# A fused transformer block with modulated norms: six dummy matrix products taken out, and the steps of four engine queues put in another order

## The edit

The six dummy products of the identity (`warm`) are taken out, and the lists of calls of PE, ACT, DVE and POOL get another order, with the two orders of shared banks (`TRANSPOSES`, `PRODUCTS`) that follow from it. No other instruction is added, removed or changed. The diff, cut to the lists' first parts, in which DVE, PE and POOL differ most:

```diff
-TRANSPOSES = ("n0 n1 n2 r n3 w n4 n5 q0 q1 d n6 n7 q2 b q3 f0 f1 q4 q5 f2 f3 q6 q7 f4 f5 f6 f7").split()
+TRANSPOSES = ("n0 w n1 n2 n3 r n4 n5 q0 q1 n6 d n7 b q2 q3 f0 q4 f1 q5 f2 q6 f3 q7 f4 f5 f6 f7").split()
-PRODUCTS = ("i0 i1 i2 wd i3 k0 m0 a0 a1 k1 q0 m1 a2 k2 wu a3 m2 k3 m3 a4 a5 a6 a7").split()
+PRODUCTS = ("i0 wd i1 i2 i3 k0 m0 a0 a1 k1 q0 m1 wu a2 k2 a3 m2 k3 a4 m3 a5 a6 a7").split()
...
 # DVE
             modulation2()
             gates()
+            stats1(4)
             save_ca()
+            mix0a()
+            phi(0)
             save_wp(2)
-            phi(0)
-            stats1(4)
+            product_low(0)
+            mix0b()
             phi(1)
-            product_low(0)
             save_wp(3)
+            mix1a()
+            product_low(1)
+            save_kv(0)
             phi(2)
-            save_kv(0)
-            product_low(1)
             divisors(0)
             divide(0)
             divisors(1)
             divide(1)
-            mix0a()
             phi(3)
             attention_out(0)
             product_top(1, r_dn)
             stats2(0)
             attention_out(1)
-            mix0b()
+            mix1b()
             save_kv(1)
-            mix1a()
             phi(4)
+            product_top(0, r_up)
+            divisors(2)
             stats2(1)
-            divisors(2)
-            mix1b()
...
 # PE
-            def warm(n):
-                if n == 0:
-                    pe.wait_ge(id_ready, 1)
-                for i in range((2, 3, 1)[n]):
-                    pe.matmul(bank[3][:, 0:P], ident[:, :], ident[:, :], start=True, stop=True)
...
             c_transpose()
-            warm(0)
-            warm(1)
             modulation1()
-            biases()
             w_transposes()
             input_weights(0)
+            modulation2()
+            biases()
+            transposes1(0)
+            wd_transpose()
+            input_weights(1)
+            first_transposes()
             ca_rows()
-            transposes1(0)
+            qk_product(0, 0)
             transposes1(1)
-            input_weights(1)
-            warm(2)
-            qk_product(0, 0)
             qk_product(0, 1)
-            modulation2()
+            transposes1(2)
+            transposes1(3)
+            input_weights(2)
             qk_product(1, 0)
-            input_weights(2)
-            transposes1(2)
-            wd_transpose()
+            spread_low(0)
+            rows_transpose()
...
 # POOL
+            bias_one()
             silu_copies()
-            bias_one()
             input_scale(1)
-            input_scale(2)
             scale1(0)
-            input_scale(3)
             scale1(1)
             scale1(2)
             scale1(3)
+            input_scale(2)
+            input_scale(3)
             columns()
             attention_diagonal()
+            scale1(4)
             scale_r(0)
             scale_r(1)
             divisor(0)
             divisor(1)
-            scale1(4)
```

More of the change, by code:

```diff
@@ L563, in _ @@
             add_beta(2)
+            scale2(0)
             scale_r(3)
-            scale2(0)
             divisor(2)
@@ L568, in _ @@
             gated(0)
+            mix1(0, q1)
             scale2(1)
-            mix1(0, q1)
             mix1(1, q2)
             mixed1()
+            scale3(0)
             mix0(0, q1)
             mix0(1, q2)
-            scale3(0)
+            divisor(4)
             gated(1)
             mixed0()
-            scale_r(4)
+            scale2(2)
             gate_w_down(0)
             scale3(1)
-            divisor(4)
+            gated(2)
+            scale2(3)
             divisor(5)
-            scale2(2)
+            scale_r(4)
+            scale3(2)
             add_beta(3)
-            scale2(3)
-            gated(2)
+            divisor(6)
+            divisor(7)
             gated(3)
-            divisor(6)
-            scale3(2)
+            scale2(4)
+            scale_r(5)
+            gate_w_down(1)
             scale3(3)
-            scale_r(5)
             add_beta(4)
-            divisor(7)
-            scale_r(6)
[L595 to L601, removed]
+            gated(4)
+            scale2(5)
+            add_beta(5)
+            gated(5)
+            scale3(4)
+            scale_r(6)
             scale3(5)
@@ L604, in _ @@
             add_beta(6)
-            add_beta(7)
             scale2(6)
             gate_w_down(2)
+            gated(6)
             scale2(7)
-            gated(6)
+            scale3(6)
             gated(7)
-            scale3(6)
+            add_beta(7)
             scale3(7)
@@ L744, in _ @@
             tanh_c()
-            save_biases()
             save_wT()
             norm1(0, 2)
+            save_biases()
             norm1(1, 2)
+            save_wdT()
             save_n1T(0)
+            norm1(2, 0)
+            save_first()
+            norm1(3, 0)
             save_n1T(1)
-            norm1(2, 0)
             clamp(0, 0)
@@ L754, in _ @@
             exps(0)
-            norm1(3, 0)
             save_n1T(2)
             clamp(1, 0)
+            norm1(4, 0)
             clamp(1, 1)
             exps(1)
+            norm1(5, 0)
+            save_n1T(3)
             clamp(2, 0)
-            save_wdT()
+            clamp(2, 1)
             save_rows()
-            clamp(2, 1)
+            save_g(0)
             exps(2)
[L765 to L769, removed]
+            save_n1T(4)
+            norm1(6, 0)
+            save_n1T(5)
             clamp(3, 0)
             clamp(3, 1)
-            save_n1T(4)
             exps(3)
-            save_n1T(5)
             save_m(0)
             save_qT(0)
-            norm1(6, 0)
             save_qT(1)
+            clamp(4, 0)
+            clamp(4, 1)
             norm1(7, 0)
-            clamp(4, 0)
             save_g(1)
-            clamp(4, 1)
             exps(4)
+            save_n1T(6)
             save_rT()
+            clamp(5, 0)
             norm2(0)
-            save_n1T(6)
-            clamp(5, 0)
+            save_q0()
             clamp(5, 1)
+            save_n1T(7)
+            save_up_bias()
+            save_m(1)
             exps(5)
-            save_q0()
-            save_n1T(7)
+            clamp(6, 0)
+            save_qT(2)
             norm2(1)
-            save_m(1)
-            clamp(6, 0)
+            save_w_up()
             clamp(6, 1)
-            save_qT(2)
             exps(6)
             save_g(2)
+            save_qT(3)
             clamp(7, 0)
+            norm3(0)
             clamp(7, 1)
-            save_up_bias()
             exps(7)
             gelu_table()
-            norm3(0)
-            save_qT(3)
-            save_w_up()
             save_h3T(0)
+            save_g(3)
             gelu(0, 0)
             gelu(0, 1)
-            norm3(1)
+            save_m(2)
+            norm2(2)
             gelu(0, 2)
             gelu(0, 3)
-            save_g(3)
+            norm3(1)
+            save_qT(4)
             save_h3T(1)
-            save_m(2)
-            norm2(2)
             norm2(3)
-            save_qT(4)
-            save_m(3)
             gelu(1, 0)
@@ L822, in _ @@
             gelu(1, 2)
+            norm3(2)
             gelu(1, 3)
             save_qT(5)
-            norm3(2)
-            norm3(3)
             save_h3T(2)
-            save_h3T(3)
+            save_m(3)
             gelu(2, 0)
@@ L832, in _ @@
             norm2(4)
+            norm3(3)
+            gelu(2, 3)
+            save_qT(6)
+            save_h3T(3)
             norm2(5)
-            save_qT(6)
-            save_qT(7)
-            gelu(2, 3)
             gelu(3, 0)
             gelu(3, 1)
+            save_qT(7)
+            norm3(4)
             gelu(3, 2)
-            norm3(4)
             gelu(3, 3)
@@ L843, in _ @@
             save_h3T(4)
-            save_h3T(5)
             gelu(4, 0)
+            norm2(6)
             gelu(4, 1)
             gelu(4, 2)
-            norm2(6)
+            save_h3T(5)
+            gelu(4, 3)
             norm2(7)
-            gelu(4, 3)
             gelu(5, 0)
             gelu(5, 1)
+            norm3(6)
             gelu(5, 2)
             gelu(5, 3)
-            norm3(6)
+            save_h3T(6)
             norm3(7)
-            save_h3T(6)
             gelu(6, 0)
@@ L1109, in _ @@
             attention_out(1)
-            mix0b()
+            mix1b()
             save_kv(1)
-            mix1a()
             phi(4)
+            product_top(0, r_up)
+            divisors(2)
             stats2(1)
-            divisors(2)
-            mix1b()
+            divisors(3)
+            divide(2)
+            up_bias_sum()
+            divide(3)
             phi(5)
-            divide(2)
-            product_top(0, r_up)
             residual(0)
+            attention_out(2)
             phi(6)
-            divisors(3)
-            attention_out(2)
-            divide(3)
             save_kv(2)
+            attention_out(3)
             phi(7)
+            stats2(2)
```

(146 more changed lines are left out.)

## The computation

```python
mod = (silu(c) @ wmod).reshape(4, 6, 1, 128)
sa, ca, ga, sb, cb, gb = (mod[:, i] for i in range(6))      # ga, gb: kept away from zero, |g| >= 0.25
# attention: linear, 16 heads of 8 channels, elu(.) + 1 as feature map, bidirectional
h = layernorm(x) * (1 + ca) + sa
q, k, v = elu(h @ Wq.T + bq) + 1, elu(h @ Wk.T + bk) + 1, h @ Wv.T + bv      # by heads
kv  = einsum('nshd,nshm->nhmd', k, v)
z   = 1 / einsum('nlhd,nhd->nlh', q, k.sum(axis=1) + 1e-6)
ctx = einsum('nlhd,nhmd,nlh->nlhm', q, kv, z)
x = x + ga * (layernorm(ctx @ Wd.T + bd + h) * gamma + beta)
# feed-forward: 128 -> 512, nine butterfly stages, gelu, nine butterfly stages, 512 -> 128
h = layernorm(x) * (1 + cb) + sb
h = gelu(butterfly(h @ W_exp + b_exp, up_weights) + up_bias)
x = x + gb * (butterfly(h, down_weights) @ W_con + b_con + down_bias)
```

## The kernel as it stood

| | before |
|---|---|
| median of 3 runs | 146.71 us (145.63 to 148.31) |
| profiled execution, its own time | 145.96 us |
| profiled execution, span | 144.1 us |
| busy: PE, DVE, ACT, POOL | 130.4, 102.1, 97.2, 98.0 us |
| chain that ended last: PE, DVE, ACT | 73%, 15%, 6% |

### Its profile

One profiled execution on the slowest core, in us unless ns is written; L12 is line 12 of the kernel. 1 busy time (PEld: TensorE's weight loads), 2 busy tenths in 40 slices (PEclk: granted clock), 3 DMA queues, 4 the chain that ended last, 5 costly groups with the idle time before them and its releaser, 6 DMA issues.

```text
span 144.1 us, 2517 instructions
## 1 busy us (share of the span) xinstructions
PE 130.4 (91%) x756; PEld 101.1 (70%) x756; DVE 102.1 (71%) x343; ACT 97.2 (67%) x194; POOL 98.0 (68%) x143
## 2 busy tenths in 40 slices
PE   3989989998659399997999999999999999999991
PEld 3659868895555178986759769649697387847880
DVE  4879699589999998889899797886919476100101
ACT  4056985979927534969598797779585988564130
POOL 7785775489928733999899889998896978200000
PEclk9999999999999956999999999999999999999999
DMA  4777002250000000000000100100022000120011
GB/s 141 242 276 190 14 11 80 65 162 2 0 5 0 0 0 2 0 0 5 0 0 0 73 5 0 73 2 0 2 74 76 0 0 0 73 77 0 18 55 73
DMA packets 7324, 6.46 MB, mean 45 GB/s; under 512 B 2654, under 2 KB 4876, under 8 KB 7312
## 3 DMA queue, kind: packets, MB, share of 16 engines
q1 hardware_dynamic: 7160, 6.18, 13.3%
q10 hardware_dynamic: 152, 0.13, 0.3%
HBM read 4.21 MB, written 2.11 MB: 44 GB/s over the span
## 4 chain that ended last, share of the span: by engine, by line
PE 73%; DVE 15%; ACT 6%; issue 3%; DMA 1%; DVEq 0%; ACTq 0%
PE bank L1325 21%; PE bank L1307 19%; PE bank L1187 7%; PE bank L1287 3%; DVE f L1059 3%; PE bank L1295 3%; PE bank L1231 2%; PE bank L1252 2%; DVE wmod_s L1043 2%; DVE qk L897 2%; PE bank L1199 2%; PE bank L1335 2%; PE bank L1321 2%; ACT e L644 1%; PE bank L1176 1%
## 5 line engine op out<-in xcount | busy, mean ns | idle before, releaser
L1325 PEld LDWEIGHTS bank<-w_down_g,act 128*128 128x128 f32 x256 | 30.3, 192 | 4.2 <-issue 4.0
L1325 PE MATMUL bank<-w_down_g,act 128*128 128x128 f32 x256 | 32.2, 278 | 0.0
L694 ACT ACTIVATE act<-bank,b_up 128x512 f32<-128x512 f32 x32 | 21.3, 686 | 13.6 <-PE bank L1307 13.4
L1307 PE MATMUL bank<-h3T,w_up 128*128 128x512 f32 x64 | 29.5, 593 | 0.0
L968 DVE TENSOR_TENSOR x<-bank,x 128x512 f32<-128x512 f32 x8 | 5.5, 689 | 22.3 <-PE bank L1325 22.3
L1307 PEld LDWEIGHTS bank<-h3T,w_up 128*128 128x128 f32 x64 | 11.2, 191 | 9.6 <-issue 9.1
L1187 PE MATMUL bank<-wp,hT 128*128 128x256 f32 x48 | 14.0, 431 | 2.8 <-DVE qk L897 2.8
L638 ACT ACTIVATE e<-bank,one 128x512 f32<-128x512 f32 x16 | 10.6, 683 | 7.1 <-PE bank L1187 7.1
L663 ACT ACTIVATE nh<-hs,nb,rs 128x128 f32<-128x128 f32 x32 | 13.2, 484 | 1.0 <-POOL nb L458 0.9
L415 POOL TENSOR_TENSOR n<-n,rep 128x512 f32<-128x512 f32 x8 | 10.2, 1272 | 5.3 <-PE bank L1199 5.3
L675 ACT ACTIVATE n<-x,nb,rs 128x128 f32<-128x128 f32 x32 | 13.0, 481 | 0.8 <-POOL nb L466 0.7
(11 more groups left out here) (155 smaller groups left out, 268.2 us busy)
## 6 DMA issues: line engine op xcount, KB each, us to landing
x<-L_attn_input_tensor_dram SPq DMA_DIRECT2D x8, 256.0 KB, 4.7
out_dram<-x SPq DMA_DIRECT2D x8, 256.0 KB, 2.0
rep<-rows_dram SPq DMA_DIRECT2D x4, 192.0 KB, 3.4
wmod_s<-in_L_wmod_dram SPq DMA_DIRECT2D x1, 256.0 KB, 3.0
q<-in_L_ffn_W_exp_dram SPq DMA_DIRECT2D x1, 256.0 KB, 3.1
wcon_s<-in_L_ffn_W_con_dram SPq DMA_DIRECT2D x1, 256.0 KB, 2.8
wmod_s<-in_L_wmod_dram ACTq DMA_DIRECT2D x1, 128.0 KB, 2.7
q<-in_L_attn_Wq_dram SPq DMA_DIRECT2D x1, 64.0 KB, 2.5
```

Of the source, the lines that this page charges most:

```text
L694: sc_e.activation(act[:, g % 2, c, :], bank[2 + u % 3][:, :], ACT.Gelu, bias=b_up[:, c:c + 1]).then_inc(gelu_done, 1)
L1307: pe.matmul(bank[2 + u % 3][:, :], w_up[:, c, :], h3T[:, g % 2, :], start=True, stop=True).then_inc(up_mm, 1)
L1325: ins = pe.matmul(to[:, t * P:(t + 1) * P], act[:, g % 2, c, t * P:(t + 1) * P], w_down_g[:, g // 2, c, :], start=False, stop=(c == CH - 1 ...
```

## On the chip

Faster: a run takes 4.5% less time than it did.

| | before | after |
|---|---|---|
| median | 146.39 us (145.63 to 148.31, 4 runs) | 139.71 us (138.72 to 140.0, 4 runs) |
| ratio, 95% interval | | 0.9548 (0.9475 to 0.9621) |
| profiled execution, its own time | 145.96 us | 140.0 us |
| profiled execution, span | 144.1 us | 138.0 us |
| busy: PE, DVE, ACT, POOL | 130.4, 102.1, 97.2, 98.0 us | 127.5, 94.6, 96.4, 95.0 us |

The kernel is 4.5% faster. Ratios here leave disturbed runs out, medians don't, so the two can differ a little.

What follows compares the result with a forecast made beforehand. TensorE was taken to bound the kernel from about 69 us, VectorE's chain of waits between 29 and 50 us. Gains of 5.2 and 1.9 us (7.1) less 1.5 give 5.6 off 146.7: 141.1 us, range 136.5 to 146.5.

Steps and rivals of the forecast that it cites:

- Both waits behind the mixes go, 5.2 us: Between 29 and 50 us, TensorE's two 2.6 us waits for `phi` would go almost wholly, 5.2 us.
- The mixes go to where VectorE has slack: `mix0a` and `mix1a` move ahead on VectorE to where it had slack, out from before `phi(3)` and `phi(4)`; no separate size.
- case for the other side: TensorE reaches full clock some 4 us later, moved mixes still hold `phi` up: about 150 us; slower by over 2%: 0.12.
- 1.9 us come back from the lower clock: Behind TensorE's second wait, eight product records took 3.78 us against 1.89 at full clock; 1.9 us would come back.
- Waits and clock together: On the path, TensorE's two waits and the lower clock behind the second: 7.1 us gained.
- The dummies are worth little: Early on TensorE, dummies fill 2.5 us of waiting for the modulation; products after them run slowly until about 12 us anyway.
- 1.5 us of new waits: `W_exp` transposes, now ahead of the first q and k products, need a late load; moved mixes delay `phi(0)` to `phi(2)`: 1.5 us lost.

## Review

### Why the time fell, and what the prediction made of it

**The main cause.** Four mixes of the butterfly weights, small operations on VectorE, stood in its queue between the attention steps, and there two of them ran beside long GpSimd operations of 128x512 elements. Each small operation then took about 1.3 us, as long as one GpSimd operation, instead of 0.28 us. TensorE waited twice 2.6 us for `phi`, the step behind the mix, and ran at the lower granted clock after the second wait (0.83 on average over 40 to 60 us). With three of the four mixes moved ahead and nothing else but what they need, the kernel took 141.4 us (ratio 0.960); the whole change took 139.7 us (0.955). With the mixes alone put back in the changed kernel the ratio rose to 0.988. That the collision makes the mixes long, and not their place, is shown by delaying three GpSimd additions in the old kernel: the mix beside them fell from 3.94 to 0.87 us in the same place, its wait on TensorE went, and the kernel took 144.2 us instead of 146.6. With the second of the two mixes put one call ahead as well, it fell from 5.01 to 0.88 us, and its wait went too. But the additions then met a third mix, so the time of a kernel with the mixes in the old place and no collision at all wasn't measured.

The durations of the mixes, in us for four operations, in all kernels whose trace bears on it:

| kernel | `mix0a` | `mix1a` | `mix1b` | longest wait of TensorE for `phi` |
|---|---|---|---|---|
| before | 3.94 | 3.97 | 1.13 | 2.6 |
| after | 0.87 | 0.92 | 1.14 | none listed |
| mixes put back | 2.91 | 4.78 | 1.14 | 2.9 |
| mixes moved alone | 0.92 | 1.43 | 1.13 | 0.9 |
| three additions later on GpSimd | 0.87 | 5.01 | 1.13 | 3.6 |
| the same, `mix1a` one call ahead | 0.86 | 0.88 | 3.64 | 3.3 |

Every duration over 2 us had a row of GpSimd operations of about 1.3 us each beside it. The Trainium skill (SBUF — State Buffer, section "SBUF: two separate sides") states that VectorE and GpSimd share one pair of ports under an exclusive lock, which a VectorE operation needs in a two-port mode or, against a GpSimd operation that reads SBUF, with two SBUF inputs, and that the loser "fully blocks". By that rule a small VectorE operation waits out one whole GpSimd operation; the traces agree, beside operations of about 1.3 us: 1.30 us in the median in the kernel before for operations with one SBUF tensor (`mix0a`, `mix1a`), and 1.10 us in the median, 1.35 us at the longest, for the operations with two (`mix1b` at 3.64 us). No row shows in which mode the operations with one SBUF tensor ran.

**Point by point.**

- *Both waits behind the mixes go, 5.2 us.* Right: none is left on the list of TensorE's waits.
- *The mixes go to where VectorE has slack.* Right in effect, but the reason was missing. The prediction gave no cause for their 3.9 us, expected the moved mixes to delay the first `phi` steps, and in its case for the other side had them hold `phi` up as long in the new place. They take 0.9 us each there, and no wait of TensorE for `phi` is listed. It didn't ask why four operations on 129 elements took 3.9 us, when another mix on the same elements took 1.14 us in the same trace.
- *1.9 us come back from the lower clock.* The mechanism was right, the size too small. The granted clock was 0.83 between 40 and 60 us before, 1.00 after. The eight q and k products behind the second wait lost 1.9 us (3.78 us against 1.89), and the two groups behind them lost 0.9 us and 0.4 us, 3.2 us in all: these took 1.91 and 1.05 us, against 1.05 and 0.60 us with three mixes moved ahead alone. Waits and clock together make 8.4 us of the 8.9 us gained in the stretch; the prediction had 7.1.
- *The dummies are worth little.* Right to about 1%: taken out of the old order they gave a ratio of 0.993 (0.989 to 0.997), put back into the new order the time was 140.1 us against 139.7.
- *1.5 us of new waits, from the late load of `W_exp` and the mixes that delay the first `phi` steps.* This is the step that failed. The loss was 3.2 us at the third running sum (L1199), by which TensorE had done the same work in both kernels. The transposes of `W_exp` waited for no load, and nothing waited for `phi`; behind the first input weights TensorE waited 0.8 us for the first norm, 0.3 us for the load of `Wd` and 0.4 us for its copy on ScalarE, 1.5 us of waits where there were 0.5 before. The larger part, by estimate some 2.5 us, is that the first products kept twice their later durations until about 18 us instead of 12: second input weights 1.62 us against 0.81, second modulation 1.71 against 0.95, transposes of `W_exp` 1.06 against 0.64. The first input weights do start 2.1 us earlier (6.57 us against 8.66), but 1.6 us of that is the product for the biases, which now stands behind them. The prediction had this only in its strongest case for the other side, and put it down to the missing dummies and a wait for `W_exp`. With the dummies put back the first products stayed slow as long, so it goes with the new order itself; which part of that order does it was not tried, and the cause stays open.

The net figure, 5.6 us predicted and 6.1 us in the spans (6.7 us between the medians), is near because the two errors, a gain too small by 1.8 us and a loss too small by 1.7 us, nearly cancel. That is luck.

### What to carry to other kernels

Where a small operation takes several times what its like takes in the same trace, look at what the neighbouring engine does beside it before you treat its duration as work: here it was a wait for GpSimd, and moving either side made it go. A collision that is only shifted in time lands on the next operation of that kind, as it did twice when the GpSimd additions were delayed, so check the whole stretch after each move. And count what a new order does to the start as well: here it gave back 3.2 us of the 8.9 us won.

### What the runs showed of the hardware

- Not every VectorE operation was held. In the kernel after, the three GpSimd additions of 128x512 elements ran from 39.51 to 43.26 us, and `phi` beside them, which reads one tensor from SBUF and one from PSUM, took 1.27 us for two operations from 39.17 us on; in the kernel before it took 1.28 us from 54.44 us on, with GpSimd idle. A step of the attention that reads two tensors from SBUF (`qn`, L924) was held like the mixes: 1.72 us in the kernel before from 34.29 us on, beside a GpSimd product of 1.27 us, and 0.69 us in the kernel after. The GpSimd addition that came next and started beside it took 1.71 us, the two behind that about 1.26 us each, so GpSimd was held as well.
- Not every long GpSimd operation holds VectorE up. `mix0b`, four operations with two SBUF tensors, took 1.14 us in the kernel before from 44.44 us on, while a GpSimd power of 128x4 elements ran from 44.01 to 45.03 us. So the operation's time in the trace isn't by itself the time for which it holds the ports, though the Trainium skill (SBUF — State Buffer, section "SBUF: two separate sides") states that whichever starts first gets the pair for the whole instruction. Here the measurement decides.
- An idle stretch of the same 2.64 us was followed by short products in the kernel before (eight of `sums(3)` in 1.16 us) and by long ones with the dummies taken out of the old order (2.08 us).
- The start at which products reach their short times moved between about 12 and 15 us in kernels with the old order of PE's early calls and between about 17 and 20 us with the new one, dummies or not; the profile's clock row reads full throughout that start.
